# GpSimd's division of a finished pair's output, and the high and low halves behind it, moved two units later in fused group norm and attention

### What does this kernel compute?

```python
# x (16, 512, 32, 32) f32; 8 heads of 64; 32 groups
h = group_norm(x, w, b)
qkv = einsum('oc,bcl->bol', qkv_w, h.reshape(B, C, L)) + qkv_b[None, :, None]
q, k, v = ...                          # (B, 8, 1024, 64) each
attn = softmax(einsum('bnqd,bnkd->bnqk', q, k) * hd ** -0.5, axis=-1)
h = einsum('bnqk,bnkd->bnqd', attn, v)  # back to (B, C, L)
h = einsum('oc,bcl->bol', proj_w, h) + proj_b[None, :, None]
return h.reshape(B, C, H, W) + x
```

### What does the change do?

On GpSimd, the two divisions stand behind the addition of unit 7 and not of unit 5, and the two low halves behind that of unit 10 and not behind unit 8 (which has no addition). On ScalarE, the two high halves stand behind the exponential of unit 9 and not ahead of that of unit 8. No operation is added or removed; waits and semaphore values stay as they are, and TensorE's, VectorE's and the DMA queue's programs too.

```diff
@@ scalar
             def pair(t, par, before, qkv, ahead, norm, proj):
                 for p in range(PERIODS):
+                    exponentials(t, 4 * p)
+                    side_evacuated(t, 2 * p)
+                    exponentials(t, 4 * p + 1)
                     if p == 2 and before:
                         output_high(t - 1, 0)
                         output_high(t - 1, 1)
-                    exponentials(t, 4 * p)
-                    side_evacuated(t, 2 * p)
-                    exponentials(t, 4 * p + 1)
                     exponentials(t, 4 * p + 2)
                     if p == 0 and before:
                         output(t - 1, 1)
@@ gpsimd
                     for u in range(4 * p, 4 * p + 4):
                         add_keys(t, u)
-                        if u == 5 and before:
+                        if u == 7 and before:
                             divide(t - 1, 0)
                             divide(t - 1, 1)
-                        if u == 8 and before:
+                        if u == 10 and before:
                             output_low(t - 1, 0)
                             output_low(t - 1, 1)
                         if u == 10 and norm:
```

### What did one profiled run look like?

One profiled execution on the slowest core, in us unless ns is written; L12 is line 12 of the kernel. 1 busy time (PEld: TensorE's weight loads), 2 busy tenths in 40 slices (PEclk: granted clock), 3 DMA queues, 4 the chain that ended last, 5 costly groups with the idle time before them and its releaser, 6 DMA issues.

```text
span 3527.7 us, 60488 instructions
## 1 busy us (share of the span) xinstructions
PE 3417.7 (97%) x23864; PEld 1442.6 (41%) x23864; DVE 2773.9 (79%) x2807; ACT 1993.5 (57%) x2409; POOL 2709.4 (77%) x1388
## 2 busy tenths in 40 slices
PE   1899999999999999999999999999999999999999
PEld 1443444444444444444444444444444444444443
DVE  7688877777877877877877877877877777877776
ACT  1355655555555555655555555555555555555554
POOL 1278878878878878878878878878878878877775
PEclk9999999999999999999999999999999999999999
DMA  2011221222221221222221222222222221221212
GB/s 97 19 49 37 59 69 55 55 73 55 56 72 55 57 71 55 58 70 55 59 69 55 56 72 55 56 72 55 56 72 55 56 72 55 57 71 43 57 53 90
DMA packets 214715, 212.23 MB, mean 60 GB/s; under 512 B 122017, under 2 KB 122273, under 8 KB 214433
## 3 DMA queue, kind: packets, MB, share of 16 engines
q1 hardware_dynamic: 214432, 208.37, 21.2%
HBM read 173.15 MB, written 34.61 MB: 59 GB/s over the span
## 4 chain that ended last, share of the span: by engine, by line
PE 91%; DVE 3%; DMA 2%; SPq 1%; ACT 1%; issue 1%; POOL 0%; DVEq 0%; POOLq 0%
PE pv L555 26%; PE side L453 10%; PE side L455 9%; PE side L454 9%; PE tile L498 8%; PE tile L539 6%; PE tile L543 6%; PE tile L541 6%; PE side L465 3%; PE side L467 3%; PE side L466 3%; PE tile L564 2%; DMA z_cols<-z_rows 1%; DVE prob_all L1009 1%; SPq L349 1%
## 5 line engine op out<-in xcount | busy, mean ns | idle before, releaser
L1134 POOL TENSOR_TENSOR key_sums_all<-key_sums_all,prob_all 128x1024 f32<-128x1024 f32 x765 | 1808.2, 2364 | 418.6 <-ACT prob_all L758 364.4
L758 ACT ACTIVATE prob_all<-prob_all,exp_bias 128x1024 f32<-128x1024 f32 x1024 | 1173.2, 1146 | 1007.6 <-DVE prob_all L1009 991.5
L993 DVE TENSOR_REDUCE neg_max<-tile 128x2 f32<-128x1024 f32 x1024 | 1250.9, 1223 | 604.9 <-PE tile L498 604.3
L1009 DVE TENSOR_TENSOR prob_all<-tile,shift 128x1024 f32<-128x1024 f32 x1024 | 1218.8, 1211 | 30.2 <-DMA shift<-neg_rows 21.1
L555 PE MATMUL pv<-prob_all,v 128*64 128x512 f32 x4096 | 936.4, 599 | 0.3 <-ACT o_raw L784 0.3
L555 PEld LDWEIGHTS pv<-prob_all,v 128*64 128x64 f32 x4096 | 270.8, 136 | 540.0 <-issue 527.9
L1131 POOL TENSOR_TENSOR key_sums_all<-prob_all 128x1024 f32<-128x1024 f32 x128 | 302.6, 2364 | 160.6 <-ACT prob_all L758 160.6
L498 PE MATMUL tile<-k_hi,q_hi 64*128 64x512 f16 x2048 | 410.5, 398 | 15.5 <-DVE neg_max L993 13.1
L539 PE MATMUL tile<-q_hi,k_hi 64*128 64x512 f16 x2048 | 389.5, 377 | 8.3 <-DVE prob_all L1009 8.3
L453 PE MATMUL side<-h_hi,w_hi 128*128 128x512 f16 x1016 | 389.2, 383 | 1.4 <-DVE w_lo L942 1.4
L541 PE MATMUL tile<-q_lo,k_hi 64*128 64x512 f16 x2048 | 389.2, 376 | 0.0
(11 more groups left out here) (124 smaller groups left out, 3320.4 us busy)
## 6 DMA issues: line engine op xcount, KB each, us to landing
shift<-neg_rows SPq DMA_DIRECT2D x256, 256.0 KB, 4.1
denom<-inverse_sums SPq DMA_DIRECT2D x256, 128.0 KB, 3.0
x_res<-in_x SPq DMA_DIRECT2D x120, 256.0 KB, 4.9
out_y<-y_tile SPq DMA_DIRECT2D x120, 256.0 KB, 3.9
x_norm<-in_x SPq DMA_DIRECT2D x58, 512.0 KB, 3.8
z_cols<-z_rows SPq DMA_DIRECT2D x256, 2.0 KB, 2.1
prob_all<-in_L_conv_qkv_w SPq DMA_DIRECT2D x3, 1024.0 KB, 13.0
o_hi<-in_x SPq DMA_DIRECT2D x4, 512.0 KB, 5.9
```

What stands on the lines that cost most here:

```text
L758: act.activation(prob[u % SLOTS], prob[u % SLOTS], ACT.Exp, bias=exp_bias[:, 0:1], scale=SCALE).then_inc(s_exp, 1)
L993: dve.tensor_reduce(neg_max[qh][:, :, j, kh], bank[:], AX_X, ALU.max, negate=True).then_inc(s_maxed, 1)
L1009: dve.tensor_tensor(prob[u % SLOTS], bank[:], shift[qh][:], ALU.add).then_inc(s_sub, 1)
L1134: pool.tensor_tensor(acc, acc, prob[u % SLOTS], ALU.add).then_inc(s_pool, 1)
```

### What were the times without the change?

| | |
|---|---|
| median of 3 runs | 3526.58 us (3525.24 to 3527.08) |
| the profiled execution's own time | 3529.52 us |
| span of the profile | 3527.7 us |
| mean granted TensorE clock | 0.996 |
| TensorE matmul busy | 3417.7 us, 97% |
| VectorE busy | 2773.9 us, 79% |
| GpSimd busy | 2709.4 us, 77% |
| ScalarE busy | 1993.5 us, 57% |
| the chain that ended last | TensorE 91% |

### What was expected?

TensorE was taken to bound the kernel where the change acts. 15 places x 3.8 us = 57 us of new waiting, added to 3526.6 us, gave 3584 us, with a range of 3568 to 3606 us.

### Faster or slower?

The edit cost 2.6% of the run time.

The changed kernel takes 3617.78 us (3616.02 to 3620.63, five runs) against 3526.58 us (3525.24 to 3528.08) before: ratio 1.0259, 95% interval 1.0245 to 1.0273, so 91.2 us slower. The time lies above the range that was forecast. TensorE's matmuls are busy for 3451.4 us, 33.7 us more than before, although their number is the same, and the span grew by 90.2 us.

The account below looks back on a forecast made before the run.

Parts of the forecast that it names:

- TensorE is the bound, and a win is not to be had: Steady part: TensorE idles 1.2 us in 2000 us, so moving GpSimd or ScalarE work wins almost nothing; chance of faster 0.01.
- The place, and how often: O0 in the first pair of an image needs that pair's low halves; pairs 4, 8, ... 60 make 15 such places.
- The length of the wait: At O0 in those first pairs: low halves end at 1435.7, O0 starts near 1435.75, 3.8 us late.
- What the additions wait for: On GpSimd in those first pairs: the exponential of unit 9, ending at 1428.58, gates the first addition.
- what a stall costs beyond its own length: Behind each O0 stall: slower matmuls from TensorE's clock, about 1.5 us, only in the range's upper end, without steady-part precedent.

### Why the time came out above the forecast range

**The main cause.** The kernel goes through four pairs of heads for each image. In the first pair of an image TensorE's first half of an output projection (called O0 here, twelve matmuls) needs the low halves that GpSimd makes in that same pair. The change put two additions (2.37 and 2.35 us) ahead of them, and TensorE waits 3.7 to 4.4 us in 15 places, 57.3 us in all. During the wait, or in three places up to 1.2 us after it, TensorE's granted clock falls from 1.00 to 0.50, that is from 2.4 to 1.2 GHz. The twelve matmuls then come every 0.43 us and not every 0.22 us, all or nearly all of them in ten places and about half of them in five, which adds 33.7 us of busy time. The sum, 91.0 us, is the measured loss of 91.2 us.

**TensorE is the bound, and a win is not to be had.** This was forecast and held: before the change it was idle for 1.2 us in 2000 us. With the change in all pairs but the first of each image, GpSimd waited 120.5 us less for the denominators by which it divides, and the kernel took 3526.97 us against 3527.51 us.

**The place, and how often.** The prediction named O0 alone, in the 15 pairs that begin an image from the second on. The trace shows 15 waits there and no other new one, and with the old order in those 15 pairs alone the whole loss is gone: that is the run of 3526.97 us.

**The length of the wait.** O0 was forecast to start 3.8 us late, by a sum of two additions and the two low halves behind ScalarE's exponential of unit 9 (a unit is 128 keys against half of the queries), which GpSimd's first addition waits for. The trace has 3.74 us of idle time as the usual value, with O0 3.89 us late, and 57.3 us as the sum of idle time, for 57 us forecast. What the additions wait for was right too: with only the low halves moved and the rest left where it was, the kernel took 3620.18 us with 58.2 us of this wait, since GpSimd waits for the exponential of unit 9 either way.

**The step that failed: what a stall costs beyond its own length.** The forecast of 3584 us held TensorE's clock at full speed behind a wait, and put the fall of the clock at nothing in the sum. Only the upper end of the range priced it, at about 1.5 us a place, on no row. It fell in all 15 places, and it costs 2.3 to 2.5 us in ten of them and 1.4 to 1.7 us in five: 2.2 us on average, so that the range ended at 3606 us and the time was 3618 us. That idling brings it on was shown twice. With 17 useless matmuls in the stall O0 started as late as in the changed kernel, ran at full clock in all 15 places, and the kernel took 3590.6 us, 27 us less than with the stall left empty. With one addition fewer ahead of the low halves the stalls were 1.25 to 1.64 us long, the clock stayed at 1.00, and the kernel took 3549.2 us, of which the wait makes 19.9 us.

**There was a precedent, but outside the steady part.** The prediction looked for one only in the steady part, where TensorE hardly idles. In the last part of the kernel before, TensorE waits once for GpSimd for about as long:

```profile
3489.48 4.13 PE L555 MATMUL pv<-prob_all,v 128*64 128x512 f32 x16
3497.01 1.07 PE L645 MATMUL tile<-key_sums_all,ones 128*32 128x512 f32 x2 [3.40 <-POOL key_sums_all L1134]
```

```profile
3494.00:3496.00 2.00, 0.00 (x0) 0.00 (x0) 2.00 (x2) 1.11 (x2) 1.86 (x2) 0.89 0.00 0
3496.00:3498.00 2.00, 0.99 (x8) 0.35 (x10) 2.00 (x2) 0.00 (x0) 2.00 (x2) 0.50 0.00 0
3498.00:3500.00 2.00, 2.00 (x12) 0.43 (x6) 1.09 (x1) 0.00 (x0) 2.00 (x2) 0.50 0.24 93
3500.00:3502.00 2.00, 2.00 (x6) 0.37 (x4) 0.00 (x0) 0.00 (x0) 0.22 (x1) 0.50 0.45 169
```

The first fence is the timeline of TensorE, the second its stretches, with the granted clock in the third column from the right. Behind 3.40 us of idle time the clock stood at 0.50 for over 4 us. Those rows would have given an estimate of the missing term: at half the rate O0's twelve matmuls, 0.22 us apart, take 12 x 0.22 = 2.6 us more, and 57 + 15 x 2.6 = 96 us is close to the 91 us measured, a little above it since the clock stays down for all twelve only in some of the places.

The Trainium skill, "TensorE: Matmul & The Clock Gate", describes such a case in another kernel under "HAM oscillation — how this bites in real kernels": a wait for data, there by DMA, between bursts of matmuls lets the clock drop, the next burst starts at the low clock, and the price is paid at every repetition. The trace agrees in that the clock is at 0.50 in 15 repetitions out of 15; in three of them the burst starts at 1.00 and the clock drops 0.2 to 1.2 us into it.

### What carries over to other kernels?

On a TensorE that never idles, price a new wait at its length plus the matmuls that run slow behind it, if it is as long as the waits behind which the same kernel's clock is seen to fall; here that made 6.1 us out of 3.8 us. Look for that precedent in the whole trace, the set-up and the last part too. It gives a chance and no certainty: the same wait of 3.40 us lowered the clock in one kernel here and not in another, as the next section shows. And before work is moved later on a helper engine, look for the one consumer that takes it soonest, also if only one step in four has it: the average margin of the others says nothing.

### What did the runs show of the hardware that was not expected?

- Single stalls of 3.74 to 4.37 us halved the granted clock in all of 15 places, stalls of 1.25 to 1.64 us in none of 15. What lies between was not tried, and stalls near the upper end differ: 3.40 us of idle time in the last part lowered the clock in the kernel before, and did not in the kernel with the filled stalls, where the matmuls behind the same 3.40 us took 0.62 us and not 1.07 us:

```profile
3559.81 0.62 PE L649 MATMUL tile<-key_sums_all,ones 128*32 128x512 f32 x2 [3.40 <-POOL key_sums_all L1138]
```

- No single long stall is needed. In the set-up of the kernel before, the clock was at 1.00 until 123 us and 0.60 on average from 123 to 124 us, behind several short waits of which the longest was 1.92 us. The same pairs of matmuls take 0.41 us ahead of the fall and 0.62 us behind it:

```profile
120.88 0.41 PE L498 MATMUL tile<-k_hi,q_hi 64*128 64x512 f16 x2 [1.92 <-DVE neg_max L993]
122.01 0.41 PE L498 MATMUL tile<-k_hi,q_hi 64*128 64x512 f16 x2 [0.72 <-DVE neg_max L993]
123.14 0.62 PE L498 MATMUL tile<-k_hi,q_hi 64*128 64x512 f16 x2 [0.72 <-DVE neg_max L993]
```

- Behind equal stalls the clock falls at different times. In the first of the 15 places of the changed kernel it was already 0.91 on average in the stretch from 372 to 374 us, and 0.50 from 374 us, while the stall ended only at 375.8 us. In another, behind the same 3.74 us, it stood at 1.00 until 1.2 us after the matmuls had started again. How long the slow phase lasts differs too (the twelve matmuls took 4.1 to 4.4 us in five places and 5.0 to 5.2 us in ten, for 2.7 us at full clock).
